# A two-layer graph network on one core: the first stage's order and the transfers that feed it

### What does this kernel compute?

```python
edge_index = jnp.stack([src, dst])
h = relu(layernorm(x))
x = x + (adj_normalized @ (h @ W0) + b0)      # adj: 0/1 edges plus eye, scaled by degree**-0.5
h = relu(layernorm(x))
xn = layernorm(h) * ln_gamma + ln_beta
# Tx0 = xn, Tx1 = prop(Tx0), Tx[k] = 2 * prop(Tx[k-1]) - Tx[k-2]; prop is a weighted sum over edges
out = sum(Tx[k] @ cheb_W[k] for k in range(5)) + cheb_b
x = x + xn @ lin_W.T + lin_b + leaky_relu(out)
```

### What does the change do?

W0 comes in two transfers, and those of W1, of the columns and of GpSimd wait until both have landed. `src_r` grows to a ring of 16 chunks and is filled by GpSimd's casting transfers from `onehot`, the high halves of W1 and W2 by casting transfers from memory (the raw halves are still loaded too), and b0 is added to x by two adding transfers. ScalarE takes the mean's factor into its sum, rounds W0's first half, then the turned x, then W0's second half, and squares afterwards; it makes more of the low `wdst_r` chunks. VectorE makes W0's low halves after the adjacency, and takes over the multiplication that gives `sup_scale`. TensorE's order in the first stage changes: 2 chunks of `weighted` stand before the adjacency product and 11 (before: 8) behind it, then 3 (before: 4) after the second turning.

```diff
...
-LOW_BY_ACT = range(6, 8)
+SRC_GROUPS = [(0, 8), (8, 8), (16, 4), (20, 4), (24, 4), (28, 4)]
+SRC_RING = 16
+LOW_BY_ACT = [0, 1, 2, 3, 8, 9]
...
+C_ORDER = [0, 2, 1, 3]
+CAST_W = (1, 2)
+ROUNDED_W = [s for s in range(NW) if s not in CAST_W]
...
             for h in range(NH):
                 sp.dma_start(x_sb[:, h], x[h * P:(h + 1) * P, :]).then_inc(in_x[h], 16)
...
-            for s in range(NW):
-                src = w0 if s == 0 else wt[s - 1]
+            w0_rows = w0.rearrange("(c p) f -> p c f", p=P)
+            sp.dma_start(raw[:, 0, 0:PC], w0_rows[:, 0:PC]).then_inc(in_w0_first, 16)
+            sp.dma_start(raw[:, 0, PC:DC], w0_rows[:, PC:DC]).then_inc(in_w[0], 16)
+            sp.wait_ge(in_w0_first, 16)
+            sp.wait_ge(in_w[0], 16)
+            sp.dma_start(col_gb[:], cols).then_inc(in_cols, 16)
+            for s in range(1, NW):
                 if s >= RAW:
-                    sp.wait_ge(whi_made, PIECE * (s - RAW + 1))
                     sp.wait_ge(wlo_made, PIECE * (s - RAW + 1))
-                sp.dma_start(raw[:, s % RAW], src.rearrange("(c p) f -> p c f", p=P)).then_inc(in_w[s % RAW], 16)
-                if s == 0:
-                    sp.dma_start(row_bias[:, 0:1], rows[:, 0:1]).then_inc(in_bias0, 16)
-                    sp.dma_start(col_gb[:], cols).then_inc(in_cols, 16)
-                elif s == RAW:
-                    sp.dma_start(row_bias[:, 1:3], rows[:, 1:3]).then_inc(in_bias1, 16)
+                sp.dma_start(raw[:, s % RAW],
+                             wt[s - 1].rearrange("(c p) f -> p c f", p=P)).then_inc(in_w[s % RAW], 16)
+                if s == RAW:
+                    sp.dma_start(row_bias[:], rows[:, 1:3]).then_inc(in_bias, 16)
...
+            def src_group(g):
+
+                first, count = SRC_GROUPS[g]
+                if first >= SRC_RING:
+                    pool.wait_ge(srcs_used, first - SRC_RING + count)
+                pool.wait_ge(onehots, first + count)
+                at = first % SRC_RING
+                pool.dma_start(src_r[:, at:at + count], onehot[:, first:first + count, 0]).then_inc(srcs[g], 16)
+
+            def cast_high(s):
+
+                if s == 2:
+                    pool.wait_ge(sup_done, NH)
+                pool.dma_start(w_hi[W_SLOT[s]][:],
+                               wt[s - 1].rearrange("(c p) f -> p c f", p=P)).then_inc(w_cast[s], 16)
+
+            pool.wait_ge(in_w0_first, 16)
+            pool.wait_ge(in_w[0], 16)
+            src_group(0)
+            src_group(1)
             pool.wait_ge(half_made, 1)
             pool.wait_ge(ve_made, 1)
             nc.gpsimd.tensor_tensor(rs[:, 0], ve[:, 0], half_neg[:], ALU.pow).then_inc(rs_made, 1)
+            for h in range(NH):
+                pool.wait_ge(u_made, NH)
+                pool.wait_ge(sq_made, NH)
+                pool.dma_start(x_sb[:, h], rows[:, 0], accum_op=ALU.add).then_inc(xb_made[h], 16)
             pool.wait_ge(deg_copied, 1)
             nc.gpsimd.tensor_tensor(dn[:], deg0[:], half_neg[:], ALU.pow).then_inc(dn_made, 1)
-            pool.wait_ge(rs_made, 1)
-            pool.wait_ge(dn_made, 1)
-            nc.gpsimd.tensor_tensor(sup_scale[:], dn[:], rs[:, 0], ALU.mult).then_inc(sscale_made, 1)
-
+
+            cast_high(1)
+            cast_high(2)
+            src_group(2)
             pool.wait_ge(ve_made, 2)
             nc.gpsimd.tensor_tensor(rs[:, 1], ve[:, 1], half_neg[:], ALU.pow).then_inc(rs_made, 1)
+            for g in range(3, len(SRC_GROUPS)):
+                src_group(g)
...
+            def high_of_w0(p):
+
+                act.wait_ge((in_w0_first, in_w[0])[p], 16)
+                part = slice(p * PC, (p + 1) * PC)
+                nc.scalar.activation(w_hi[0][:, part], raw[:, 0, part], ACT.Copy).then_inc(whi_made, 1)
...
                 act.wait_ge(in_x[h], 16)
-                nc.scalar.activation(scratch[:], x_sb[:, h], ACT.Copy, accum_out=x_sum[:, h:h + 1]).then_inc(sum_made, 1)
-                act.wait_ge(sum_made, h + 1)
-            for h in range(NH):
+                nc.scalar.activation(scratch[:], x_sb[:, h], ACT.Copy, scale=-1.0 / D,
+                                     accum_out=x_nmean[:, h:h + 1]).then_inc(mean_made, 1)
                 act.wait_ge(mean_made, h + 1)
+            for h in range(NH):
                 nc.scalar.activation(u[:, h], x_sb[:, h], ACT.Relu, bias=x_nmean[:, h:h + 1]).then_inc(u_made, 1)
-            for h in range(NH):
-                nc.scalar.activation(scratch[:], x_sb[:, h], ACT.Square, bias=x_nmean[:, h:h + 1],
-                                     accum_out=x_sq[:, h:h + 1]).then_inc(sq_made, 1)
-                act.wait_ge(sq_made, h + 1)
-            high(0)
+            high_of_w0(0)
             for i in range(2):
                 act.wait_ge(turned, NH)
                 nc.scalar.activation(t_hi[:, 2 * i:2 * i + 2], t_ps[i][:].rearrange("p (c n) -> p c n", c=2),
                                      ACT.Copy).then_inc(thi_made, 1)
-            wdst(0, range(13))
+            high_of_w0(1)
+            for h in range(NH):
+                nc.scalar.activation(scratch[:], x_sb[:, h], ACT.Square, bias=x_nmean[:, h:h + 1],
+                                     accum_out=x_sq[:, h:h + 1]).then_inc(sq_made, 1)
+                act.wait_ge(sq_made, h + 1)
+            wdst(0, range(4))
+            wdst(1, range(2))
             act.wait_ge(deg_done, 1)
             nc.scalar.activation(deg0[:], deg_ps[:, 0:2 * NH].rearrange("p (h t) -> p h t", t=2)[:, :, 0],
                                  ACT.Copy).then_inc(deg_copied, 1)
-            src_chunks(0, 4)
-            wdst(0, range(13, 14))
+            wdst(1, range(2, 4))
...
+            wdst(0, range(4, 9))
             for h in range(NH):
                 act.wait_ge(sscale_made, 1)
                 act.wait_ge(sup_done, h + 1)
                 nc.scalar.activation(sup_hi[:, h], sup_ps[h][:], ACT.Copy,
                                      scale=sup_scale[:, h:h + 1]).then_inc(suphi_made, 1)
-            src_chunks(4, 4)
-            wdst(1, LOW_BY_ACT)
-            wdst(0, range(14, 16))
+            wdst(0, range(9, 12))
+            wdst(1, range(8, 10))
...
+            t_low(0)
             dve.wait_ge(eye_made, 1)
             for q in range(NH):
                 dve.wait_ge(counted, 1)
                 nc.vector.scalar_tensor_tensor(out=adj[:, q], in0=count_ps[q][:, 0:N], scalar=1.0,
                                                in1=eye[:, P - q * P:P - q * P + N], op0=ALU.min,
                                                op1=ALU.add).then_inc(adj_made, 1)
+            t_low(1)
+            low(0, 0)
             low(0, 1)
-
-            dve.wait_ge(in_bias0, 16)
-            for h in range(NH):
-                nc.vector.tensor_tensor(x_sb[:, h], x_sb[:, h], row_bias[:, 0], ALU.add).then_inc(xb_made, 1)
-            wdst_low(0, 4)
+            dve.wait_ge(rs_made, 1)
+            dve.wait_ge(dn_made, 1)
+            nc.vector.tensor_tensor(sup_scale[:], dn[:], rs[:, 0], ALU.mult).then_inc(sscale_made, 1)
+            wdst_low(4, 4)
             for h in range(NH):
                 dve.wait_ge(suphi_made, h + 1)
                 nc.vector.scalar_tensor_tensor(out=sup_lo[:, h], in0=sup_ps[h][:], scalar=sup_scale[:, h:h + 1],
                                                in1=sup_hi[:, h].bitcast(F32), op0=ALU.mult,
                                                op1=ALU.subtract).then_inc(suplo_made, 1)
-            wdst_low(4, 2)
-
+            wdst_low(10, 2)
...
+                    for j, c in enumerate(C_ORDER):
                         if s == 1 and (a, w, h) == (0, 0, 0):
                             if c < DC // 2:
                                 pe.wait_ge(xhi_made_act, c + 1)
                             else:
-                                pe.wait_ge(xhi_made, 1)
+                                pe.wait_ge(xhi_made, c - DC // 2 + 1)
...
-            pe.wait_ge(tlo_made, 2)
-            times_weight(sup_ps, 0, 0, [(1, 0)], False, False)
             pe.wait_ge(adj_made, NH)
             pe.wait_ge(onesr_made, 1)
             for h in range(NH):
@@ -678,42 +706,52 @@
                     mm = nc.tensor.matmul(deg_ps[:, 2 * h:2 * h + 2], adj[:, q, h * P:(h + 1) * P], ones_r[:],
                                           start=q == 0, stop=q == NH - 1)
             mm.then_inc(deg_done, 1)
-            times_weight(sup_ps, 0, 1, [(1, 0)], False, False)
-            low_wait(0)
-            for h in range(NH):
-                times_weight(sup_ps, 0, h, [(0, 1)], False, True).then_inc(sup_done, 1)
-
+            pe.wait_ge(tlo_made, 2)
+            for h in range(NH):
+                times_weight(sup_ps, 0, h, [(1, 0)], False, False)
+            for p in range(PIECE):
+                pe.wait_ge(wlo_made, p + 1)
+                for h in range(NH):
+                    for c in range(p * PC, (p + 1) * PC):
```

(143 more changed lines are left out.)

17 lines of the change are left out of this document (7 added, 10 removed).

### What does the profiler show before the change?

How to read it: one execution, slowest core, us unless ns; L and a number is a source line. 1 busy time by engine, 2 the same in 40 slices (tenths; PEclk the granted TensorE clock), 3 DMA queues, 4 the chain that set the end, 5 groups by cost and what they waited for, 6 DMA issues and landing times.

```text
span 88.8 us, 1146 instructions
## 1 busy us (share of the span) xinstructions
PE 81.5 (92%) x386; PEld 64.4 (72%) x386; DVE 68.4 (77%) x114; ACT 52.6 (59%) x90; POOL 6.8 (8%) x14
## 2 busy tenths in 40 slices
PE   5999939998994999999999999999999999999960
PEld 3678627883781888888888888888878887888830
DVE  2899997896997899999949443393288399696990
ACT  5297599978999899999992064380246220220000
POOL 7000015070004000000000003000000000000000
DMA  0769930039600000278900390001830000000023
GB/s 15 258 239 328 363 121 7 0 52 392 265 0 4 0 4 0 28 289 262 367 6 0 103 364 5 0 0 11 325 137 7 0 0 0 0 0 0 0 116 120
DMA packets 5141, 9.29 MB, mean 105 GB/s; under 512 B 656, under 2 KB 912, under 8 KB 5136
## 3 DMA queue, kind: packets, MB, share of 16 engines
q1 hardware_dynamic: 5136, 9.23, 30.0%
HBM read 8.70 MB, written 0.52 MB: 104 GB/s over the span
## 4 chain that ended last, share of the span: by engine, by line
PE 71%; DMA 8%; DVE 6%; ACT 3%; POOL 3%; issue 2%; SPq 2%; DVEq 0%; POOLq 0%; ACTq 0%
PE bank L660 41%; PE bank L769 13%; PE bank L697 12%; DMA raw<-w 8%; PE bank L619 2%; DVE sup_lo L437 2%; PE bank L711 2%; DVE stats L459 1%; ACT w_hi L258 1%; POOL rs L237 1%; PE bank L722 1%; POOL sup_scale L234 1%; ACT t_hi L294 1%; SPq L195 1%; DVE x L448 1%
## 5 line engine op out<-in xcount | busy, mean ns | idle before, releaser
L397 DVE TENSOR_TENSOR w_lo<-raw,w_hi 128x1024 fp32r<-128x1024 f32 x14 | 16.6, 1218 | 1.0 <-ACT w_hi L258 1.0
L660 PE MATMUL bank<-w_hi,t_hi 128*128 128x512 f32 x56 | 14.6, 396 | 1.3 <-ACT t_hi L294 1.3
L258 ACT ACTIVATE w_hi<-raw 128x1024 fp32r<-128x1024 f32 x14 | 14.0, 1053 | 2.4 <-DMA raw<-w 1.4
L697 PE MATMUL bank<-wdst_r,src_r 128*128 128x512 f32 x64 | 15.4, 392 | 0.0
L660 PE MATMUL bank<-w_hi,t_lo 128*128 128x512 f32 x56 | 14.4, 393 | 0.0
L660 PE MATMUL bank<-w_lo,t_hi 128*128 128x512 f32 x56 | 14.4, 396 | 0.0
L697 PEld LDWEIGHTS bank<-wdst_r,src_r 128*128 128x128 f32 x64 | 11.9, 188 | 2.6
L266 ACT ACTIVATE wdst_r<-onehot,ew_hi 128x256 fp32r<-128x256 bf16 x32 | 13.4, 503 | 0.0
L660 PEld LDWEIGHTS bank<-w_hi,t_hi 128*128 128x128 f32 x56 | 10.4, 188 | 3.9 <-ACT t_hi L294 1.6
L660 PEld LDWEIGHTS bank<-w_lo,t_hi 128*128 128x128 f32 x56 | 10.5, 188 | 2.4
L660 PEld LDWEIGHTS bank<-w_hi,t_lo 128*128 128x128 f32 x56 | 10.4, 188 | 2.3
(11 more groups left out here) (103 smaller groups left out, 93.6 us busy)
## 6 DMA issues: line engine op xcount, KB each, us to landing
raw<-wt SPq DMA_DIRECT2D x6, 1024.0 KB, 5.3
raw<-w SPq DMA_DIRECT2D x1, 1024.0 KB, 7.2
x_sb<-x SPq DMA_DIRECT2D x2, 256.0 KB, 2.9
row_bias<-rows SPq DMA_DIRECT2D x1, 512.0 KB, 6.1
row_bias<-rows SPq DMA_DIRECT2D x1, 256.0 KB, 7.4
out<-res SPq DMA_DIRECT2D x1, 256.0 KB, 2.0
out<-res SPq DMA_DIRECT2D x2, 128.0 KB, 1.8
ed_i<-edges SPq DMA_DIRECT2D x1, 32.0 KB, 1.8
```

Of the source, the lines that this page charges most:

```text
L258: nc.scalar.activation(w_hi[slot][:, part], raw[:, s % RAW, part], ACT.Copy).then_inc(whi_made, 1)
L397: nc.vector.tensor_tensor(w_lo[slot][:, part], raw[:, s % RAW, part], w_hi[slot][:, part].bitcast(F32), ALU.subtract).then_inc(wlo_made, 1)
L660: mm = nc.tensor.matmul(ps[h][:], (t_hi, t_lo)[a][:, c, h * P:(h + 1) * P], (w_hi, w_lo)[w][slot][:, c], start=first and n == 0 and c == 0 ...
L697: mm = nc.tensor.matmul(aw_ps[m][:], src_r[:, (c // GRP) % 2, c % GRP, m * P:(m + 1) * P], wdst_r[:, c].rearrange("p t n -> p (t n)"), sta ...
```

### How long did it take before?

| what | us |
|---|---|
| time, median of 3 runs (90.47 to 91.43) | 90.77 |
| span of the profiled execution | 88.8 |
| TensorE busy | 81.5 |
| VectorE busy | 68.4 |
| ScalarE busy | 52.6 |
| GpSimd busy | 6.8 |

### What did the forecast say?

TensorE was taken to bound the kernel, busy 81.5 of 88.8 us. Gains of 1.3, 0.4 and 1.0 us made 2.7 us, less about 0.4 us: 2.3 us off 90.77 us, so 88.5 us, range 86.8 to 92.3 us.

### Did it help?

The kernel now needs 4.0% more time.

The changed kernel takes 94.53 us (median of 4 runs, 93.9 to 96.69) against 90.62 us for the kernel before. The ratio is 1.040 (95% interval 1.035 to 1.044): slower by about 3.6 us. The profiled span grows from 88.8 to 92.9 us.

What follows compares the result with a forecast made beforehand.

Steps and rivals of the forecast that it cites:

- W0 sooner: First stage: W0 lands some 2 us sooner and the first product directly follows the counting, gaining 1.3 us.
- the scaled support sooner: First stages: the scaled support, which waited for GpSimd's `sup_scale`, can start a little sooner, gaining about 0.4 us.
- Weighted chunks fill the wait for the normalized x1: Before the second turning: weighted chunks moved ahead fill 1.0 of the 1.3 us TensorE waits for the normalized x1.
- 0.4 us set against the gain for GpSimd's issues and late casting transfers: Transfers: about 0.4 us of loss counted for GpSimd's issues and for casting transfers that land late.
- way to a slower kernel: New traffic behind W0: added x only at about 26 us, TensorE stands still, about 92.5 us; slower by over 1%: 0.24.
- What ScalarE and VectorE are spared lies off the path behind the first stage: Behind the first stage: work spared on ScalarE and VectorE is off the path; no gain counted for it.
- TensorE's own work stays the same: TensorE, busy 81.5 of 88.8 us: its work is unchanged, so only its first-stage waits, 3.0 us, can be gained.

### Why was the prediction wrong?

The prediction was 88.5 us with a range of 86.8 to 92.3 us; measured were 94.53 us, a ratio of 1.040 to the kernel before (90.62 us).

**The main cause** is two new waits of TensorE with a fall of its clock behind them: 3.64 us for weighted chunk 12, behind a late x + b0, and 1.62 us for chunk 17, behind W1's low halves on VectorE. With x + b0 put back on VectorE alone the kernel took 93.27 us (ratio 1.021); with VectorE's order put right alone, 92.42 us (1.010); with both, 89.74 us (0.992, interval 0.988 to 0.997). From 1.040 to 0.992 is 4.8 points, some 4.3 us of 90.6 us: the whole loss. The steps of the sum, one by one:

**W0 sooner, 1.3 us, and the scaled support sooner, 0.4 us: right.** The first product starts 1.74 us sooner (11.11 us, not 12.85 us), and the scaled support is read at 19.14 us, not 20.24 us. Up to the end of the adjacency product TensorE stood still for 2.91 us in all before, and for 1.13 us after: 1.78 us gained, where 1.7 us were counted. It brought x1 no sooner: even with x + b0 and VectorE's order both put right, x1 starts at 23.24 us, against 23.08 us before; there TensorE waits 0.94 us for the first `src_r` group and does two weighted chunks (1.19 us) ahead of the adjacency product.

**Weighted chunks fill the wait for the normalized x1, 1.0 us of 1.3 us: wrong.** Twelve of the 13 chunks were done at 26.81 us. The last of them needs a low part that VectorE makes behind x1's statistics, and with x1 late its wait became 3.64 us. With x + b0 and VectorE's order put right, waits of 0.3 and 0.4 us are left there.

**0.4 us set against the gain for GpSimd's issues and late casting transfers: here the sum failed.** The term had no row behind it, and what came in its place is the wait of 3.64 us. The prediction named the danger itself, in its way to a slower kernel: b0 added by transfer would be there only at about 26 us. It gave slower a chance of 0.24. That is what happened: x1's additions began at 24.20 and 26.32 us. That the 26 us were met is in part luck. The prediction put W1 and two megabytes of `src_r` one after the other, at 5.3 us for a megabyte from 7.5 us on; in the trace W1 came through the other queue beside them and landed at about 15.7 us, and the two megabytes of `src_r`, issued from 9.79 us on, took 13.0 us, 6.5 us each. The adding transfers, issued from 13.51 us on, landed behind them, after 11.3 us in the middle. In the kernel before, with the queue to themselves, the same adding transfers take 4.7 us and the kernel 90.51 us (ratio 0.998). With the second megabyte issued behind the adding transfers, these took 7.8 us and x1 was on time. The Trainium skill says in "DMA: Bandwidth & Descriptors", section "SWDGE vs HWDGE vs iDMA", that only one queue is allocated for the transfers that GpSimd issues. The trace agrees: all 6.82 MB that GpSimd issued went through one queue. The Trainium skill's formula in that page, section "Anatomy of one DMA", gives about 4.4 us for a megabyte, an estimate (2.0 us and 1 MB at 436 GB/s). Here a megabyte took 6.5 us beside the weights' transfers, at 330 to 333 GB/s in all between 13.5 and 26.8 us, and the measurement decides.

**"What ScalarE and VectorE are spared lies off the path behind the first stage": the step that was missing.** The change moved chunks 16 to 19 on TensorE, from behind the products with W2 to ahead of those with the low halves of W1. VectorE's order was not moved with it: it still makes W1's low halves ahead of the low part of chunks 17 to 19, where TensorE now needs chunk 17 first. That is 1.62 us of waiting that no transfer makes. I did not go through the order of VectorE behind the second turning. Moving these chunks ahead, alone, brought the time to 92.42 us (ratio 1.010).

**"TensorE's own work stays the same": its clock did not.** The granted clock was 0.50 (1.2 GHz) from within the wait of 3.64 us, at about 29.5 us, to about 36.3 us. When the first wait was filled with idle products, the fall came after the second one, of 2.04 us, and the time stayed at 94.48 us. Before, with waits of 1.3 us, the profile shows 1.00 throughout. The Trainium skill tells in "TensorE: Matmul & The Clock Gate", section "HAM oscillation", of a kernel whose products wait for transfers in every pass of its loop and start each pass at the low clock. The trace agrees in kind, with 0.50 behind this wait.

**How the loss divides** can only be estimated, since no run held the clock through both waits. The profiled spans of the change (92.9 us) and of the kernel with both parts put right (87.7 us) differ by 5.2 us. In the change, chunk 12 starts 2.2 us later (30.45 us, not 28.25 us); from there to the end of the first products with W1 7.63 us pass and not 5.47 us, 2.2 us more, most of them at the low clock; and from there to the next products with W1, where the second wait lies, 3.55 us pass and not 2.65 us, 0.9 us more. The parts are not independent: with the clock high, TensorE came to chunk 17 sooner and waited 2.04 us or 2.4 us for it.

**What is left of the change** is a gain of about 0.7 us, where 2.3 us had been forecast. With both parts put right TensorE's waits between 4 and 60 us are still 2.5 us in all, against 3.0 us before, and 1.5 us of them are for `src_r`: casting transfers that land late cost more than 0.4 us there too.

### What carries over to other kernels?

Treat GpSimd's transfers as one line of waiting customers: add up the megabytes that are issued ahead of an urgent small transfer, price them by a rate measured under the same load (here 6.5 us for a megabyte, not 5.3 us), and compare the landing with the instruction that reads it. If the sum does not fit, another order may only change who waits (94.06 us with the order changed, against 94.53 us). Here it was better to send the small urgent operand by another queue, as a plain transfer, and to add it on VectorE. When work is moved on the busiest engine, read the feeding engine's program beside it: here one pair of lines in the wrong order made a wait of 1.62 us, more than the 0.7 us that the rest of the change gained.

### What did the runs show of the hardware?

Two casting transfers of 1 MB each from one on-chip buffer to another, issued one behind the other, landed 8.8 and 12.0 us after their issue, 6.5 us for a megabyte, where a plain megabyte of weights took 5.3 us in the middle; casting W1 from memory behind them took 14.9 us. A small transfer in the same queue landed behind the megabytes ahead of it: 256 KB took 4.7 us with the queue to itself, 7.8 us behind one megabyte and 11.3 us behind two.

A wait of TensorE can be paid for twice. Behind waits of 3.64 us (the change), 3.46 us (VectorE's order put right alone) and 3.83 us (the second `src_r` group behind the adding transfers), and in another run behind one of 2.04 us, it worked for some microseconds at 1.2 GHz, so that eight products that take 1.99 us took 3.34 us. Not every such wait brings it: with x + b0 alone put back, the profile has a wait of 2.4 us and a clock of 1.00 throughout, while the other three executions of the same kernel have a mean clock of 0.981. The kernel before shows a mean clock of 0.975 to 0.981 too, in 3 of 25 executions (92.21 to 92.74 us); no trace shows where it fell in these.
